# A chunked scan moved from VectorE to ScalarE, and gate logits computed in column groups

**Profiler page.** One profiled execution on the slowest core, in us unless ns is written; L12 is line 12 of the kernel. 1 busy time (PEld: TensorE's weight loads), 2 busy tenths in 40 slices (PEclk: granted clock), 3 DMA queues, 4 the chain that ended last, 5 costly groups with the idle time before them and its releaser, 6 DMA issues. The chain is left out here.

```text
span 1887.0 us, 22830 instructions
## 1 busy us (share of the span) xinstructions
PE 1651.2 (88%) x8588; PEld 1106.1 (59%) x8588; DVE 1015.0 (54%) x2271; ACT 543.3 (29%) x1180; POOL 731.7 (39%) x883
## 2 busy tenths in 40 slices
PE   4389988897989898987449999999999999999997
PEld 2265746565666656574327666677576655666664
DVE  3788898989898998884631101111113333434431
ACT  3261616162533526131211122111212222222221
POOL 1238585766666675831032333432332111011100
PEclk9689899999999899979669999999999999999999
DMA  3110110111111111100422233331331000000000
GB/s 110 28 30 15 26 43 15 51 24 29 45 29 46 28 34 23 41 13 23 145 89 41 63 81 84 89 80 27 84 56 12 1 23 23 23 23 23 12 12 11
DMA packets 108317, 77.98 MB, mean 41 GB/s; under 512 B 57384, under 2 KB 101424, under 8 KB 108208
## 3 DMA queue, kind: packets, MB, share of 16 engines
q1 hardware_dynamic: 95920, 59.74, 11.2%
q0 software_dynamic: 12288, 16.79, 5.3%
HBM read 51.34 MB, written 25.17 MB: 41 GB/s over the span
## 5 line engine op out<-in xcount | busy, mean ns | idle before, releaser
L383 DVE SCALAR_TENSOR_TENSOR a_firT<-a_v_ch,a_fir_lw,a_firT 128x511 f32<-128x511 f32 (+14 forms) x480 | 362.6, 820 | 0.0
L1546 DVE TENSOR_SCALAR ex_ye<-ps,gT 128x256 f32<-128x256 f32 x64 | 30.9, 483 | 389.8 <-PE ps L1911 389.8
L1911 PE MATMUL ps<-ex_w,ex_mid 128*128 128x256 f32 x1024 | 224.0, 379 | 0.0
L1898 PE MATMUL ps<-ex_gx,ex_w 128*128 128x512 f32 x512 | 222.3, 594 | 0.0
L1911 PEld LDWEIGHTS ps<-ex_w,ex_mid 128*128 128x128 f32 x1024 | 193.9, 190 | 29.8 <-issue 4.3
L1731 POOL DMA_INDIRECT acc_dram<-ex_ye,idxT x64 | 100.2, 1566 | 278.6 <-DVE ex_ye L1546 278.4
L1794 ACT ACTIVATE ex_mid<-ps 128x512 f32<-128x512 f32 x128 | 76.4, 597 | 381.6 <-PE ps L1898 381.6
L1898 PEld LDWEIGHTS ps<-ex_gx,ex_w 128*128 128x128 f32 x512 | 97.4, 191 | 118.5 <-issue 118.2
L718 POOL TENSOR_TENSOR a_prod<-a_Yp,a_spare 128x126 f32<-128x126 f32 (+22 forms) x217 | 119.5, 551 | 110.0 <-DMA a_Yp<-y_dram 94.4
L1112 PE MATMUL ps<-a_firT,a_w_f 128*128 128x512 f32 x256 | 125.6, 614 | 20.3 <-DVE a_firT L383 20.3
L720 POOL TENSOR_TENSOR a_spare<-a_spare,a_prod 128x126 f32<-128x126 f32 (+22 forms) x217 | 114.4, 527 | 17.0
(11 more groups left out here) (279 smaller groups left out, 2981.0 us busy)
## 6 DMA issues: line engine op xcount, KB each, us to landing
ex_w<-in_L_ffn_w SPq DMA_DIRECT2D x16, 1024.0 KB, 8.9
a_xa<-in_L_attn_hidden_states SPq DMA_DIRECT2D x8, 512.0 KB, 4.1
a_xr<-in_L_attn_hidden_states SPq DMA_DIRECT2D x8, 512.0 KB, 4.7
a_Yp<-y_dram SPq DMA_DIRECT2D x16, 256.0 KB, 3.8
acc_dram<-a_xr SPq DMA_DIRECT2D x8, 512.0 KB, 2.9
xn_dram<-a_gxn SPq DMA_DIRECT2D x8, 512.0 KB, 3.2
l_xw<-acc_dram SPq DMA_DIRECT2D x8, 512.0 KB, 3.9
out<-l_xw SPq DMA_DIRECT2D x8, 512.0 KB, 2.9
```

The source lines that it names most:

```text
L383: nc.vector.scalar_tensor_tensor(out[:, kind, c, s:], v, w[:, c, n - 1 - s:n - s], out[:, kind, c, s:], ALU.mult, ALU.add).then_inc(fir_st ...
L1898: ins = mm(ps[:, up_bank(e, half, f), :], w1[j][:, c, f * P:(f + 1) * P], gx[j][:, c, half * 512:(half + 1) * 512], start=c == 0, stop=c = ...
L1911: ins = mm(dn_slot(n), mid[half][:, f, (n % 4) * CAP:(n % 4 + 1) * CAP], w2[j][:, f, :], start=f == 0, stop=f == FB - 1)
```

**Starting point.**

| | whole span | one steady round, 389.0 to 491.8 us |
|---|---|---|
| length | 1887.0 us | 102.8 us |
| TensorE products busy | 1651.2 us | 89.48 us |
| VectorE busy | 1015.0 us | 93.01 us |
| ScalarE busy | 543.3 us | 41.97 us |
| GpSimd busy | 731.7 us | 69.98 us |
| TensorE clock granted, 1.00 is full | 0.94 | 0.97 |

**Reference program.**

```python
q, k, v = (silu(causal_conv4(x @ W)) for W in (W_q, W_k, W_v))   # 4 heads of 64
beta = sigmoid(x @ W_b)
att = inverse of the unit triangular matrix of -(beta k) k^T, per chunk
u, w = att @ (v * beta), att @ (k * beta)
for each chunk:                                  # the scan
    u_adj = u_i - w_i @ S
    o_i = q_i @ S + local @ u_adj
    S = S + k_i^T @ u_adj
fir_s, fir_l = causal FIR of v with 3 and 31 taps, per channel
hid = gelu(concat(x, fir_s, fir_l, o) @ W_fuse1 + b_fuse1)        # 1024 -> 512
logits = hid @ W_fuse2 + b_fuse2                                  # 512 -> 16
out = rmsnorm(mix of fir_s, fir_l, o, v by weights of the logits) @ W_o
```

**Change tried.** The scan's VectorE work goes to ScalarE: the copy of u, the copies of the diagonal blocks of S (off-diagonal blocks are zeroed once) and the scaling of o by head. So do the two normalizations, now x * rstd + off, with off made on GpSimd. TensorE makes u inside the scan, in PSUM, and subtracts w @ S in the same place by accumulation; before, u and w came from one product of 128 columns a head, now each has one of 64. VectorE's FIR steps are split 24 / 15 / 29 over the two rounds and run without a break in `main`, instead of 20 / 25 / 23 between scan operations. The gate adds the long FIR blocks (inputs 4 and 5) last. The logits are made transposed: each of the four blocks of `hid` is multiplied by 32 columns of weights into its own 32 partitions; ScalarE copies the result out, and in the next `join` a product with a stacked identity (`fold`) adds the four groups. In `join` on VectorE the sums for the norms of keys and queries, the scales and the mask of the second half come earlier.

```diff
 NSOLVE = 3 + 2 * 31
 
...
+                    scales(b)
+                if e is not None:
                     o_sums(e, 1)
+                rest_of(4)
+                if e is not None:
+                    o_norm(e, 1)
+                if b is not None:
+                    masked_loc(b, 0)
+                rest_of(4)
+                if e is not None:
+                    add_out(e, 0)
+                if b is not None:
+                    masked_loc(b, 1)
                 rest_of(3)
-                if b is not None:
-                    scales(b)
-                if e is not None:
-                    o_norm(e, 1)
-                if b is not None:
-                    masked_loc(b, 0)
-                rest_of(8)
-                if e is not None:
-                    add_out(e, 0)
-                rest_of(10)
                 if e is not None:
                     add_out(e, 1)
                     route_stats(e)
-                if b is not None:
-                    masked_loc(b, 1)
                 if b is not None and b + 1 < B:
                     norm_stats(b + 1)
 
             def main(b, d, e, nxt):
...
-                    last(3)
-                    scan(d, 2)
-                    last(5)
-                    scan_u(d, 3)
-                if e is not None:
-                    route_rows(e)
-                if nxt is not None:
-                    norm_rows(nxt)
-                if d is not None:
-                    scan(d, 3)
+                if d is not None:
+                    fir(d, FIR_EARLY + FIR_JOIN, NFIR)
                 if b == 0:
                     solve_first()
-                more(FIR_EARLY)
+                if b is not None:
+                    fir(b, 0, FIR_EARLY)
                 if e is not None:
                     route_scores(e)
 
             norm_stats(0)
-            norm_rows(0)
             stages(join, main)
 
         @block.gpsimd
...
+            def k_pow(b, p):
                 pool.wait_ge(ss_ready, b * 6 + 3 * p + 3)
-                pool.tensor_tensor(rs[b % 2][:, 2 * p:2 * p + 2, :], ss[:, 16 * p:16 * p + 16].rearrange("p (t h) -> p t h", t=2),
-                                   mhalf[:, 0:16].rearrange("p (t h) -> p t h", t=2), ALU.pow).then_inc(rs_ready, 1)
+                pool.tensor_tensor(rs[b % 2][:, 2 * p:2 * p + 2, 0:H], ss[:, 16 * p:16 * p + 16].rearrange("p (t h) -> p t h", t=2)[:, :, 0:H],
+                                   mhalf[:, 0:8].rearrange("p (t h) -> p t h", t=2), ALU.pow).then_inc(rs_ready, 1)
+
+            def q_pow(b):
+                pool.tensor_tensor(rs[b % 2][:, :, H:2 * H], ss[:].rearrange("p (t h) -> p t h", t=NT)[:, :, H:2 * H],
+                                   mhalf[:, 0:16].rearrange("p (t h) -> p t h", t=NT), ALU.pow).then_inc(rs_ready, 1)
 
...
+            def u_out(d, t):
+                act.wait_ge(u_ps, d * 4 + t + 1)
+                nc.scalar.activation(uadj[:, t, :], bank(0 if t else 7, 0, D), ACT.Copy).then_inc(u_ready, 1)
+
+            def s_out(d, t):
+
+                act.wait_ge(s_ps, d * 3 + t + 1)
+                for a in range(2):
+                    q = slice(64 * a, 64 * a + 64)
+                    ins = nc.scalar.activation(S[q, t % 2, :, 64 * a:64 * a + 64], ps[q, 6, 0:D].rearrange("p (a c) -> p a c", a=DB)[:, :, 64 * a:64 * a + 64], ACT.Copy)
+                ins.then_inc(s_ready, 1)
+
+            def d_out(d, t, e):
+                act.wait_ge(o_ps, d * 4 + t + 1)
+                if t == 0:
+                    act.wait_ge(rs_ready, d * 3 + 3)
+                    if e is not None:
+                        act.wait_ge(mixb_ready, e * 8 + 8)
+                for h in range(H):
+                    at = h * DK
+                    ins = nc.scalar.activation(d_tok[:, t, at:at + DK], bank(1, at, at + DK), ACT.Copy, scale=rs[d % 2][:, t, H + h:H + h + 1])
+                ins.then_inc(d_ready, 1)
+
+            def dT_out(d, t):
+                act.wait_ge(dT_ps, d * 4 + t + 1)
...
+            def norm_rows(b):
+                act.wait_ge(rstd_ready, 2 * b + 2)
+                need(act, xT_ps, b * 2)
+                for t in range(NT):
+                    nc.scalar.activation(xn[:, t, :], xa[:, t, :], ACT.Identity, bias=off[:, t:t + 1], scale=rstd[:, t:t + 1]).then_inc(xn_ready, 1)
...
-                    for t in range(NT):
-                        act.wait_ge(dT_ps, d * 4 + t + 1)
-                        nc.scalar.activation(dT[:, :, t * P:(t + 1) * P], bank(7, (t % 2) * D, (t % 2 + 1) * D).rearrange("p (a c) -> p a c", a=DB),
-                                             ACT.Copy).then_inc(dT_ready, 1)
-                    if e is not None:
-                        route_out(e)
+                    u_out(d, 0)
+                    s_out(d, 0)
+                    d_out(d, 0, e)
+                    u_out(d, 1)
+                    s_out(d, 1)
+                    d_out(d, 1, e)
+                    u_out(d, 2)
+                    dT_out(d, 0)
+                    s_out(d, 2)
+                    d_out(d, 2, e)
+                    u_out(d, 3)
+                    dT_out(d, 1)
+                    d_out(d, 3, e)
+                    dT_out(d, 2)
+                    dT_out(d, 3)
+                if e is not None:
+                    route_rows(e)
+                if nxt is not None:
+                    norm_rows(nxt)
+                if e is not None:
+                    route_out(e)
+                if d is not None:
                     for m in range(4):
                         act.wait_ge(hid_ps, d * 4 + m + 1)
                         nc.scalar.activation(hidT[:, m, :], bank(2 + m), ACT.Gelu, bias=b_f1[:, m:m + 1]).then_inc(hid_ready, 1)
-                elif e is not None:
-                    route_out(e)
+                    act.wait_ge(lgT_ps, d + 1)
+                    nc.scalar.activation(lgT[:], bank(6), ACT.Copy).then_inc(lgT_ready, 1)
 
...
-                if t >= 2:
-                    pe.wait_ge(wT_ready, d * 4 + t - 1)
-                for h in range(H):
-                    ins = mm(bank(6 + t % 2, h * P, (h + 1) * P), TT[:, t * H + h, 0:P], vk[:, t, h, :, :].rearrange("p k c -> p (k c)"), start=True, stop=True)
-                ins.then_inc(uw_ps, 1)
...
-                for hb in range(DB):
-                    ins = nc.tensor.transpose(bank(6 + t % 2, hb * P, (hb + 1) * P), w_tok[t % 2][:, hb * P:(hb + 1) * P], eye)
+                for t in (2 * g, 2 * g + 1):
+                    for h in range(H):
+                        at = t % 2 * D + h * DK
+                        ins = mm(bank(6 + g, at, at + DK), TT[:, t * H + h, 0:P], vk[:, t, h, 1, :], start=True, stop=True)
+                ins.then_inc(w_ps, 1)
+
...
+            def u_of(d, t, e):
+
+                if t == 1 and e is not None:
+                    pe.wait_ge(x1_ready, e * 4 + 4)
+                if t >= 2:
+                    pe.wait_ge(u_ready, d * 4 + t)
+                for h in range(H):
+                    at = h * DK
+                    ins = mm(bank(0 if t else 7, at, at + DK), TT[:, t * H + h, 0:P], vk[:, t, h, 0, :], start=h == 0, stop=t == 0, skip_group_check=True)
+                if t == 0:
+                    ins.then_inc(u_ps, 1)
+
+            def u_less(d, t):
 
                 pe.wait_ge(s_ready, d * 3 + t)
-                pe.wait_ge(wT_ready, d * 4 + 4)
-                if t >= 2:
-                    pe.wait_ge(u_ready, d * 3 + t - 1)
                 for hb in range(DB):
...
-                ins.then_inc(ws_ps, 1)
-
-            def scan_out(d, t):
-
+                    at = hb * P
+                    ins = mm(bank(0, at, at + P), nwT[:, t, hb, :], S[:, (t - 1) % 2, hb, :], start=False, stop=True, skip_group_check=True)
+                ins.then_inc(u_ps, 1)
+
+            def scan_s(d, t):
+
+                pe.wait_ge(u_ready, d * 4 + t + 1)
+                for hb in range(DB):
+                    ins = mm(bank(6, hb * P, (hb + 1) * P), k_tok[d % 2][:, t, hb * P:(hb + 1) * P], uadj[:, t, hb * P:(hb + 1) * P],
+                             start=t == 0 and hb == 0, stop=t == NT - 2 and hb == DB - 1, skip_group_check=True)
+                ins.then_inc(s_ps, 1)
+
+            def scan_o(d, t):
+                pe.wait_ge(u_ready, d * 4 + t + 1)
                 if t:
                     pe.wait_ge(d_ready, d * 4 + t)
-                    pe.wait_ge(u_ready, d * 3 + t)
-                else:
-                    pe.wait_ge(u_in, d * 4 + 4)
-                if t < NT - 1:
-                    for hb in range(DB):
-                        ins = mm(bank(6, hb * P, (hb + 1) * P), k_tok[d % 2][:, t, hb * P:(hb + 1) * P], uadj[:, t, hb * P:(hb + 1) * P],
-                                 start=t == 0 and hb == 0, stop=t == NT - 2 and hb == DB - 1, skip_group_check=True)
-                    ins.then_inc(s_ps, 1)
                 for hb in range(DB):
+                    at = hb * P
                     if t:
```

(208 more changed lines are left out.)

74 lines of the change are left out of this document (16 added, 58 removed).

**Outcome.** Run time went up by 2.1%.

The change makes the kernel slower: 1936.19 us (median of 4 runs, 1926.58 to 1939.66) against 1895.18 before, a ratio of 1.0208, 95% interval 1.0165 to 1.025. The forecast was 1850 (1828 to 1876). The profiled execution after has a span of 1931.0 us.

What follows compares the result with a forecast made beforehand. TensorE's waits on VectorE were taken to set the round: about 9 us less waiting, minus 2.6 for split products and about 1 of new waits, with logits changes, net 5 to 6; eight rounds save about 45, giving 1850 us (1828 to 1876).

Steps and rivals of the forecast that it cites:

- the first of the forecast: First attention block's steady round: TensorE's waits set it; shrinking three gains about 9 us, net 5 to 6 a round.
- all three of 3.8, 2.8 and 2.6 us: TensorE's waits on VectorE: sums into xr 3.8, last FIR step 2.8, scaled Gram matrix 2.6; to shrink about 9 in all.
- a term put at nothing: Ten FIR steps leave the stretch before the sums into xr, helping shrink three waits by about 9 us; no cost given.
- TensorE's longest wait: In a steady round of the first attention block, TensorE waits 3.8 us for VectorE's sums into xr.
- The gain of TensorE's and VectorE's own work: Per round: VectorE loses some 8 us of work, TensorE's three waits shrink about 9; net gain 5 to 6 us.
- an exposed alternation of TensorE and ScalarE in the scan: At all four chunks, 3 us each: 12 a round against 6 gained, about 1940 us; slower by over 0.2%: chance 0.07.
- the logits on four column groups: Logits took 3.7 us; four products on column groups cost between a quarter of that and all of it.
- the fold: Adding the logits' four groups: the fold and its copy give about 1 us of the logits' gain back.
- splitting u and w: Sixteen products of 128 columns become thirty-two of 64: 4.1 us become about 6.7, so 2.6 more on TensorE.

**Why the prediction was wrong.**

**What was measured, and its main cause.** The kernel took 1936 us instead of 1895, because a loop that the sum did not contain became the bound of a round: GpSimd's triangular solve, with the store and load around it. The change put 49 instead of 32 FIR steps of VectorE beside each solve, which, with two small products of 0.8 us that the change itself gave GpSimd, lengthened it from 40.5 to 46.4 us, and TensorE then waited 4 to 10 us a round for its result. With 10 of the 31 solve steps left out, and every other engine's work kept, the changed kernel took 1856.7 us; with the same steps left out the kernel before stayed at 1894.9. With the solve whole but the FIR steps beside it cut to 8 columns, the solve took 31 us and the kernel 1851.2.

**The step that failed** was the first of the forecast, 1850 us from a round 5 to 6 us shorter: that TensorE's visible waits set the round, so that taking them away shortens it. They did go, all three of 3.8, 2.8 and 2.6 us. But the solved inverse had been ready only 8.8 us ahead of its use, which shows in no list of waits of TensorE, and the prediction did not look at that. With it went a term put at nothing: ten FIR steps moved out of the stretch before TensorE's longest wait were counted as a gain, and where they went, beside the solve, as no cost. A round 5 to 6 us shorter and a solve 5.9 us longer together ask for more than 8.8.

**The low clock behind the new wait** made the loss larger. For the same list of TensorE's products, the stretch from the first product on the inverse to the store of the next matrix took 45.2 us in the changed kernel and 39.3 with the solve cut. At 39.3 the loop would close in 39.3 + 54.7 + 7.6 = 101.6 us, an estimate, about the 102.1 before the change; at 45.2 it takes 107.5. Five useless products put on TensorE ahead of the wait, 4.5 us of added work, made the kernel 20.7 us faster (1915.5 us), still about 20 us slower than before the change: the 64 small records on the inverse took 2.1 instead of 3.4 us in five of seven rounds, the stretch 41.9 instead of 45.2, and the round 104.4. So about half of the 5.9 us of the stretch comes from the clock behind this wait. The rest goes with the 32 records that make w, behind another wait of TensorE, for v: they took 7.09 us in some rounds and about 4 in others. They did so too with the FIR steps cut to 8 columns, where the wait for the inverse is gone, and their cause is open. The granted clock of 170 to 800 us was 0.88 in the changed kernel, and 0.93 with the useless products as with the solve cut. The page "TensorE: Matmul & The Clock Gate" of the Trainium skill, section "What's actually happening", says that the gate goes by how busy the engine has been lately, and has two levels, 1.2 and 2.4 GHz; by that rule, the trace agrees: eight records of the projection took 5.54 us behind the 6.0 us wait for the inverse, and 3.70 where no such wait stands.

**What part of the change did it.** The new split of the FIR steps: put back alone (20 / 25 / 23 instead of 24 / 15 / 29), the kernel took 1905.1 us, so 31 of the 41 us are its work. This share and the 20.7 us of the useless products overlap, since without the wait there is no low clock behind it. The other 10 us belong to what was left, among it the solve at 43 to 44 us, with 40 FIR steps beside it, since the scan and normalization work no longer lies between them. They were not taken apart further.

**Why FIR steps slow the solve.** Beside them an operation of 128x81 on GpSimd took 0.68 us, and 0.36 where VectorE did short operations on 4 columns. In the kernel before, one of 128x110 took 0.74 us beside them and 0.44 beside a normalization of 128x256, so it is not enough that VectorE is busy. A FIR step reads two large tensors from SBUF, the on-chip memory, and a normalization one; they differ in length as well, and no run separates the two. The page "SBUF — State Buffer" of the Trainium skill, section "Who interferes with whom", says that a VectorE instruction with two SBUF inputs contends with a GpSimd instruction that reads SBUF, for a port pair that they share. The trace agrees in the direction, by the 0.74 and 0.44 us; that the ports are the reason is not shown by a run.

**What was right in the sum.** The gain of TensorE's and VectorE's own work is there when the loop doesn't bind: 1856.7 us with the solve cut, against 1850 forecast, and a round of 97.2 us, 4.9 shorter than before, against 5 to 6. The forecast's one way to a slower kernel was an exposed alternation of TensorE and ScalarE in the scan. Its figure, 1940 us, came close by luck, not by its cause: TensorE's list of waits in the round has 0.6 us for the scan's copies on ScalarE. Single terms: the logits on four column groups took 1.89 us instead of 3.74, and the fold 0.96; splitting u and w cost 4.07 us for w and four times about 1.0 for u against 4.1 for both, some 4 us instead of the 2.6 forecast. There the price was misread: the forecast took 0.105 us for a record of 64 columns, but eight of them took 1.00 us before the change, 0.125 each, which gives 8.0 us for 64 records. The sum also left out TensorE's wait for v, which grew from 0.5 to 1.8 us a round.

**What to carry to other kernels.**

An engine that nobody waits for can still be close to the bound: measure how long its result lies ready before it is used, and count that slack against both the shorter round and anything that slows that engine. Before work is moved in time on one engine, look at what runs beside it on the other engines: here 17 more FIR steps beside a solve went with 5.9 us more for it. When a new wait appears on TensorE, compare its products behind the wait with the same ones elsewhere: here two groups of them, behind a wait of 6.0 us, took 3.1 us longer.

**What the hardware showed that was not expected.**

- VectorE's FIR steps and GpSimd's solve slow each other. In the kernel before, ten steps in a row ahead of a solve took 6.53 us (0.65 each) and five beside it 4.02 (0.80 each). A solve of the same 62 operations took 31 us with the FIR steps beside it cut to 8 columns, 40.5 with 32 full steps, 43.3 with 40, and 46.4 with 49.
- Useless work on the busiest engine paid: five products of 0.9 us just ahead of a wait took the changed kernel from 1936.2 to 1915.5 us.
- The same products (32 records of 64 columns) took 4.07 us in one round of the changed kernel and 7.09 us in the next (451.1 and 555.5 us), each a few products behind a wait of 1.85 us.
